# Graph attention on eight cores: masks made in pairs, more groups added by transfers, comparisons between the copies of the projection

**Profiler page.** How to read it: one execution, slowest core, us unless ns; L and a number is a source line. 1 busy time by engine, 2 the same in 40 slices (tenths; PEclk the granted TensorE clock), 3 DMA queues, 4 the chain that set the end, 5 groups by cost and what they waited for, 6 DMA issues and landing times.

```text
span 94.5 us, 2718 instructions; the slowest of 8 cores (92.8 to 94.5 us)
## 1 busy us (share of the span) xinstructions
PE 80.4 (85%) x1115; PEld 76.2 (81%) x1115; DVE 80.0 (85%) x177; ACT 76.2 (81%) x138; POOL 18.3 (19%) x34
## 2 busy tenths in 40 slices
PE   0259999999999999999999999999999999978000
PEld 0237999448989999999999999999999999967000
DVE  0502899689999999999999999999999898767990
ACT  5000879899999999999999999999999999990020
POOL 5989995000000000003300003300002000000000
PEclk9999999999999999999999999999999999999955
DMA  1999999999999999940982005880000730000003
GB/s 52 125 283 354 261 67 69 70 72 71 77 75 73 71 75 70 72 32 0 111 89 29 7 0 55 84 90 0 0 7 0 75 39 7 0 0 7 0 0 111
DMA packets 3180, 6.33 MB, mean 67 GB/s; under 512 B 352, under 2 KB 736, under 8 KB 3168
## 3 DMA queue, kind: packets, MB, share of 16 engines
q0 software_dynamic: 1872, 3.41, 46.9%
q1 hardware_dynamic: 1152, 2.62, 10.3%
q10 hardware_dynamic: 144, 0.13, 0.4%
HBM read 10.88 MB, written 0.26 MB: 118 GB/s over the span
## 4 chain that ended last, share of the span: by engine, by line
ACT 67%; PE 14%; DVE 8%; DMA 5%; issue 2%; SPq 0%; DVEq 0%
ACT xT L307 38%; ACT own_below L307 27%; PE acc L700 9%; DMA xT<-x_t 5%; PE acc L676 2%; PE acc L724 2%; ACT own_parts L321 1%; DVE y L650 1%; ACT features L327 1%; DVE stats L633 1%; DVE heads L614 1%; DVE kmat L403 1%; DVE jmat L495 1%; DVE y L626 1%; DVE own_below L416 1%
## 5 line engine op out<-in xcount | busy, mean ns | idle before, releaser
L724 PE MATMUL acc<-own_parts,kmat 128*128 128x198 bf16 (+1 forms) x592 | 48.0, 235 | 0.5 <-DVE kmat L403 0.3
L724 PEld LDWEIGHTS acc<-own_parts,kmat 128*128 128x128 fp8e4 x592 | 43.6, 96 | 0.9 <-DVE kmat L403 0.9
L307 ACT ACTIVATE xT<-srows,features 128x512 int8<-128x512 f32 x64 | 42.7, 966 | 0.0
L466 DVE TENSOR_TENSOR own_parts<-own_parts 128x528 f32<-128x528 f32 (+2 forms) x32 | 22.6, 705 | 0.4
L307 ACT ACTIVATE own_below<-srows,features 128x512 int8<-128x512 f32 x32 | 22.8, 1129 | 0.0
L724 PE MATMUL acc<-own_parts,edges 128*128 128x99 bf16 x368 | 20.6, 208 | 0.2 <-DVE own_parts L466 0.2
L724 PEld LDWEIGHTS acc<-own_parts,edges 128*128 128x128 fp8e4 x368 | 18.6, 96 | 0.4 <-DVE own_parts L466 0.4
L284 POOL DMA_DIRECT2D kmat<-edges x5 | 4.3, 862 | 53.7 <-PE acc L724 53.7
L403 DVE SCALAR_TENSOR_TENSOR kmat<-edges,xT 128x512 uint32<-128x512 uint32 x16 | 11.0, 685 | 1.5 <-ACT xT L307 1.2
L327 ACT COPY features<-acc 128x396 f32<-128x396 f32 (+1 forms) x11 | 5.0, 481 | 8.3 <-PE acc L700 8.2
L461 DVE TENSOR_TENSOR own_parts<-features,et 128x528 f32<-128x528 f32 (+2 forms) x16 | 11.3, 704 | 0.2 <-ACT et L338 0.2
(11 more groups left out here) (68 smaller groups left out, 42.2 us busy)
## 6 DMA issues: line engine op xcount, KB each, us to landing
edges<-adj_t POOLq DMA_DIRECT2D x8, 256.0 KB, 20.9
xT<-x_t SPq DMA_DIRECT2D x3, 512.0 KB, 7.2
kmat<-edges POOLq DMA_DIRECT2D x5, 256.0 KB, 4.4
xT<-x_t SPq DMA_DIRECT2D x2, 256.0 KB, 4.7
y<-x_own SPq DMA_DIRECT2D x1, 256.0 KB, 8.7
wts<-weights SPq DMA_DIRECT2D x1, 129.0 KB, 2.1
out<-y ACTq DMA_DIRECT2D x1, 128.0 KB, 2.0
out<-y SPq DMA_DIRECT2D x1, 128.0 KB, 2.1
```

Source lines behind the costliest of these rows:

```text
L307: nc.scalar.activation(below[g % CSLOTS][:, i * ROWS:(i + 1) * ROWS].bitcast(i8), srow[h] if h else s_negative[:, :], ACT.Sign, bias=t[:, ...
L466: ins = nc.vector.tensor_tensor(sides[:, :, :, part, :], sides[:, :, :, part - 1, :], upper[:, :, :, part - 1, :, 1], ALU.subtract)
L724: return nc.tensor.matmul(sums(h, j)[:, of], masks[:, cols].bitcast(fp8), parts16[h % VSLOTS][:, b * GT + i, 1::2][:, of], start=b == 0 an ...
```

**Old kernel.**

| What | Value |
|---|---|
| runs | 95.59, 96.2, 96.31 us, median 96.2 us |
| profiled execution, span of the slowest core | 94.5 us (cores 92.8 to 94.5 us) |
| busy over the span | PE 80.4, DVE 80.0, ACT 76.2, POOL 18.3 us |
| busy from 50 to 60 us | PE 10.00, DVE 9.96, ACT 10.00 us |
| products with edges, 99 columns | 368, 20.6 us busy, 56 ns each |
| products with `kmat`, 198 or 99 columns | 592, 48.0 us busy |
| transfers `edges` into `kmat` | 5 of 256 KB, 4.4 us to landing |

**Reference program.**

```
ht = (x @ W) split in 4 heads of 32 columns
src, tgt = ht . a[:32], ht . a[32:]                 # one number per node and head
e = src[n] + tgt[m];  e = e if e >= 0 else 0.01 * e
e = e where adj[n, m] > 0, else -9e15
h = softmax(e, over m) @ ht                          # 4096 x 4096 for each head
out = layernorm(x + h)                               # x is 4096 x 128
```

**Modification.** The mask instruction takes two groups at once for groups 2 to 27, and `kmat` has 16 slots instead of 8. Both halves of `below` lie in one tensor, into which x is first loaded. Eleven groups instead of five are added by transfers, and the four by exclusive or are the last four. Three comparisons move from VectorE's set to ScalarE between copies 1, 4 and 7, and VectorE takes three later ones. The sums over x stand elsewhere. 29 dummy products go ahead of the projection, where there were none. The splits of head 2 take 16 tiles instead of 8. The side work of VectorE (`s` a split step, `c` a conversion of edges, `r` a read of sums, the other letters the combination) is put elsewhere.

```diff
-    CSLOTS, KSLOTS, JSLOTS, VSLOTS = 16, 8, 2, 3
+    CSLOTS, KSLOTS, JSLOTS, VSLOTS = 16, 16, 2, 3
-    last_of = [place_of[h, G - 1] for h in range(H)]
-    run_tiles += [(2, n * 8, n * 8 + 8) for n in range(4)] + [(3, 0, 16), (3, 16, 32)]
+    run_tiles += [(h, first, first + 16) for h in range(2, H) for first in (0, 16)]
-    XOR_GROUPS = (13, 28, 30, 31)
-    ADDED_GROUPS = {9: 13, 11: 15, 16: 20, 18: 22, 24: 28}
-    BESIDES = {0: "ssssc", 1: "scsss", 2: "ss", 3: "sss", 4: "ss", 5: "scs", 6: "ccs", 7: "ss", 9: "cs", 10: "ss",
-               11: "s", 12: "sss", 13: "cs", 14: "sss", 15: "srr", 17: "sr", 18: "s", 19: "s", 20: "srss", 21: "ssm",
-               22: "d", 23: "sas", 24: "si", 25: "r", 26: "s", 27: "qsr", 28: "y", 29: "mdai"}
-    BY_VECTOR = tuple(place_of[0, n // GT] * GT + n % GT for n in range(20))
+    PAIRS = tuple(range(2, 28, 2))
+    UNITS = [(g, g + 1) if g in PAIRS else (g,) for g in range(ALLG) if g - 1 not in PAIRS]
+    XOR_GROUPS = (28, 29, 30, 31)
+    ADDED_GROUPS = {9: 15, 10: 14, 11: 15, 17: 21, 18: 23, 19: 24, 21: 25, 23: 27, 24: 28, 26: 29, 27: 29}
+    last_of = [max([place_of[h, G - 1]] + [at for g, at in ADDED_GROUPS.items() if GROUPS[g][0] == h]) for h in range(H)]
+    BESIDES = {0: "scs", 1: "ss", 2: "ssscssscsss", 4: "scsss", 6: "sscscss", 8: "s", 10: "ss", 12: "scss", 14: "sssrsr",
+               16: "rr", 18: "sm", 20: "dsa", 22: "sisq", 24: "yss", 26: "s", 28: "rr", 29: "md", 30: "ai"}
+    HEAD_0_AHEAD, ACT_AHEAD_AFTER = 23, (1, 4, 7)
+    BY_VECTOR = tuple(place_of[0, n // GT] * GT + n % GT for n in (0, *range(1 + len(ACT_AHEAD_AFTER), HEAD_0_AHEAD)))
...
-    SUM_AFTER = {0: 0, 1: 1, 5: 2, FILLS - 1: 3}
-    LAST_SUM_AT, TOTAL_AT = 3, 4
-    WARM, HOLE, IDLE = 0, 6, 6
+    SUMS_AHEAD = 2
+    SUM_AFTER = {3: 2, 6: 3, FILLS - 1: 4}
+    TOTAL_AT = 4
+    WARM, HOLE, IDLE = 29, 6, 6
...
+            for n in range(SUMS_AHEAD):
+                sum_nodes(n)
             for p in range(FILLS):
                 act.wait_ge(proj_filled, p + 1)
...
+                if p in ACT_AHEAD_AFTER:
+                    compare(own_tiles.pop(0))
                 if p in SUM_AFTER:
                     sum_nodes(SUM_AFTER[p])
...
-                if g == LAST_SUM_AT:
-                    sum_nodes(len(SUMS) - 1)
...
+            def make_k(unit):
...
+                if last >= KSLOTS:
+                    dve.wait_ge(group_summed, max(read_for_good(g - KSLOTS) for g in unit if g >= KSLOTS) + 1)
+                dve.wait_ge(below_ready, by_act_before((last + 1) * GT))
...
+                nc.vector.scalar_tensor_tensor(kmat[:, first % KSLOTS:first % KSLOTS + count, :].bitcast(u32),
+                                               of_edges, MINUS_BITS,
+                                               below_slots[:, slots[0]:slots[-1] + 1:step_of, :].bitcast(u32),
+                                               ALU.bitwise_or, ALU.bitwise_and).then_inc(k_ready, count)
...
-            keep_busy(WARM)
-
+            keep_busy(WARM // 2)
             pe.wait_ge(amask_ready, 1)
...
+            keep_busy(WARM - WARM // 2)
             pe.wait_ge(wsrc_ready, 1)
```

More of the change, by code:

```diff
@@ L67, in graph_attention_residual_norm @@
     place_of = {group: g for g, group in enumerate(GROUPS)}
-    last_of = [place_of[h, G - 1] for h in range(H)]
     below_slot = [g // 2 if g % 2 == 0 else OWN_CSLOTS + (g // 2 + 1) % (CSLOTS - OWN_CSLOTS) for g in range(CSLOTS)]
-    run_tiles = [(h, first, end) for first, end in ((0, 4), (4, 8), (8, 16), (16, 24), (24, 32)) for h in range(2)]
-    run_tiles += [(2, n * 8, n * 8 + 8) for n in range(4)] + [(3, 0, 16), (3, 16, 32)]
+    CONVERTED = tuple((k, k + 1) for k in range(G))
+    RUN_CUTS = (0, 4, 8, 16, 24, 32)
+    run_tiles = [(h, first, end) for first, end in zip(RUN_CUTS, RUN_CUTS[1:]) for h in range(2)]
+    run_tiles += [(h, first, first + 16) for h in range(2, H) for first in (0, 16)]
     TINY = float(2.0 ** -100)
@@ L139, in graph_attention_residual_norm @@
         wts = sb("wts", [P, 2 * F + 2], fp32)
-        xT = sb("xT", [P, N], fp32)
         y = sb("y", [P, NT, F], fp32)
         edges = sb("edges", [P, G, GC], u8)
-        own_below = sb("own_below", [P, OWN_CSLOTS, GC], u8)
+        below_slots = sb("below_slots", [P, CSLOTS, GC], u8)
         kmat = sb("kmat", [P, KSLOTS, GC], u8)
@@ L173, in graph_attention_residual_norm @@
         warmed = sb("warmed", [P, 1], fp32)
+        xT = below_slots[:, OWN_CSLOTS:CSLOTS, :].rearrange("p s c -> p (s c)").bitcast(fp32)
         xoT = xT[:, 0:ROWS]
@@ L182, in graph_attention_residual_norm @@
         a_cols = wts[:, 2 * F:2 * F + 2]
-        late_below = xT[:, :].bitcast(u8).rearrange("p (s c) -> p s c", c=GC)
-        below = [own_below[:, i, :] if i < OWN_CSLOTS else late_below[:, i - OWN_CSLOTS, :] for i in below_slot]
+        below = [below_slots[:, i, :] for i in below_slot]
         parts = [own_parts[:, v, :, :].rearrange("p t c -> p (t c)") for v in range(VSLOTS)]
@@ L296, in compare @@
                         act.wait_ge(scores_copied, 1)
+                if k == own_tiles_after_projection:
+                    act.wait_ge(proj_read, FILLS)
+                elif k < own_tiles_after_projection:
+                    act.wait_ge(proj_read, (b * GT + i) // PER + 1)
                 if k == first_late:
@@ L313, in _ @@
             first_late = next(k for k in own_tiles if below_slot[k // GT] >= OWN_CSLOTS)
+            own_tiles_after_projection = own_tiles[len(ACT_AHEAD_AFTER)]
             def sum_nodes(n):
@@ L329, in _ @@
                     proj_read, 1)
+                if p in ACT_AHEAD_AFTER:
+                    compare(own_tiles.pop(0))
                 if p in SUM_AFTER:
                     sum_nodes(SUM_AFTER[p])
-            act.wait_ge(proj_read, FILLS)
             for _ in range(EARLY):
@@ L383, in _ @@
                 [P, H - 1, P])).then_inc(wsrc_ready, 1)
[L385 to L406, removed]
+            def convert(first, end):
+                for k in range(first, end):
+                    dve.wait_ge(adj_in[k], 16)
+                nc.vector.tensor_scalar(edges[:, first:end, :].bitcast(u32), edges[:, first:end, :].bitcast(u32), EDGE_SHIFT,
+                                        EDGE_BITS, ALU.logical_shift_right, ALU.bitwise_and).then_inc(adj_converted, end - first)
@@ new lines, in make_k @@
+            def make_k(unit):
+                first, last, count = unit[0], unit[-1], len(unit)
+                chunks_of = [GROUPS[g][1] for g in unit]
+                slots = [below_slot[g % CSLOTS] for g in unit]
+                dve.wait_ge(adj_converted, chunks_of[-1] + 1)
+                if last >= KSLOTS:
+                    dve.wait_ge(group_summed, max(read_for_good(g - KSLOTS) for g in unit if g >= KSLOTS) + 1)
+                dve.wait_ge(below_ready, by_act_before((last + 1) * GT))
+                if by_vector_before((last + 1) * GT) > by_vector_before(first * GT):
+                    dve.wait_ge(below_by_vector, by_vector_before((last + 1) * GT))
+                if count == 1 or chunks_of[0] < chunks_of[-1]:
+                    of_edges = edges[:, chunks_of[0]:chunks_of[-1] + 1, :].bitcast(u32)
+                else:
+                    of_edges = edges[:, chunks_of[0], :].bitcast(u32).unsqueeze(1).broadcast_to([P, count, GC // 4])
+                step_of = slots[-1] - slots[0] if count > 1 else 1
+                nc.vector.scalar_tensor_tensor(kmat[:, first % KSLOTS:first % KSLOTS + count, :].bitcast(u32),
+                                               of_edges, MINUS_BITS,
+                                               below_slots[:, slots[0]:slots[-1] + 1:step_of, :].bitcast(u32),
+                                               ALU.bitwise_or, ALU.bitwise_and).then_inc(k_ready, count)
@@ L427, in copy_s @@
                     "p j h -> p h j")).then_inc(s_copied, 1)
+            own_fills = list(OWN_FILLS)
             for k in BY_VECTOR[:BEFORE_TMAX]:
-                if k in OWN_FILLS:
-                    copy_s(OWN_FILLS.index(k))
+                while own_fills and k >= own_fills[0]:
+                    copy_s(OWN_FILLS.index(own_fills.pop(0)))
                 compare(k)
@@ L445, in _ @@
             by_vector_left = list(BY_VECTOR[BEFORE_TDIFF:])
-            convert(0)
+            convert(*CONVERTED[0])
             dve.wait_ge(et_ready, 1)
@@ L510, in _ @@
             split_step()
-            make_k(0)
+            make_k(UNITS[0])
             def sum_parts(h, i):
@@ L550, in _ @@
             left = {what: [slice(0, 2), slice(2, 3)] for what in "mdaiqy"}
[L551 to L557, removed]
+            chunks, banks_left = list(CONVERTED[1:]), [(h, i) for h in range(H - 1) for i in range(HEAD_BANKS)]
+            for unit in UNITS[:-1]:
+                if unit[0]:
+                    make_k(unit)
+                for g in unit:
+                    if by_xor(g):
+                        make_j(g)
+                if TOTAL_AT in unit:
```

(6 more changed lines are left out.)

**Effect.** Run time went up by 2.2%.

The changed kernel takes 98.5 us (median of six runs, 97.43 to 100.12) against 96.04 us before (median of six runs, 95.59 to 96.51). The ratio is 1.0225, 95% interval 1.0169 to 1.0281: slower by about 2.2 us. The profiled execution took 98.37 us; its slowest core spans 96.7 us, the others 94.3 to 96.2 us. The ratios leave out executions in which a group of cores was slower at a lower mean clock (in the kernel before too, two or more cores then ran near 0.82) or that took over 1.5% longer than the fastest of their kernel.

A forecast was written before the change was run, and what follows sets the result against it. ScalarE was taken as the chain from 20 us to the end of the mask work, with TensorE and VectorE almost as full. 96.2 - 3.7 + 1.0 = 93.5 us; expected 93.3 us, 91.6 to 95.6 us eight times in ten.

The forecast's parts named there:

- The last comparison should come 3 to 3.7 us earlier: ScalarE: sum of 1.04 us and three comparisons (1.7 us) move earlier, first copies gain about 1.3 us; fuller projection counts against.
- The term for the start: Projection on TensorE: 29 dummy products ahead bring first copies, 1.34 us apart, towards the later 0.68 us; about 1.3 us.
- Thirteen pairs and six joined split steps save 3.0 us: VectorE: joining two 528-element instructions (0.705 us each) into one of 1056 (1.254 us) saves 0.156 us, 19 times.
- TensorE saves 3.8 us with six more groups that read 99-column masks: TensorE: six more groups read masks instead of edges and masks, about 0.6 us each, 3.8 us; it can follow.
- I add 1 us to the tail: TensorE behind the last comparison: deferred additions of groups 24, 26, 27 and four exclusive-or groups in the last five groups.
- The sum, 96.2 - 3.7 + 1.0 us: Whole kernel: earlier last comparison and longer tail give 93.5 us, with 93.3 us the likeliest.
- The rival named: Paired masks and a VectorE block starve TensorE, transfers for 26 and 27 land late: about 97.5 us; slower by over 1%: 0.07.
- the block of eleven steps behind groups 2 and 3: Part of the slower case: this VectorE block, with paired masks, starves TensorE; no size of its own.

**Why the prediction was wrong.**

The main cause of the slower kernel: transfers that add edges to masks come too close together near the end. TensorE waits for the last two 2.24 us on the slowest core (had each landed in the 4.4 us of before, some 0.3 us would be left, an estimate from their issue times), and on four of the eight cores of the profiled execution it then runs at half its clock for some 3 us, 1.23 us more. With these two results read behind later products, and nothing else changed, the median core (the median span of all cores that ran at their usual clock, over all executions) took 93.9 us, against 95.25 us for the changed kernel and 93.3 us before: 1.35 of 1.95 us. The 0.6 us that are left are less than what the later start costs: in that variant the first product of the groups comes 1.3 us later than before. The same two late reads, together with one conversion of edges moved behind the masks that it held up, took the median core of the kernel without dummy products from 94.6 to 92.7 us on another chip, where the kernel before has 93.5 us.

Point by point:

- "The last comparison should come 3 to 3.7 us earlier": it came 1.9 us earlier (80.5 against 82.4 us, medians of the cores). The run of comparisons did get 2.8 us shorter, as summed (a 1.04 us sum and three comparisons of 0.58 us). The term for the start was wrong: dummy products ahead of the projection were to give 1.3 us and group 0 started 0.9 us later. They do bring the first copies closer (0.99 us apart instead of 1.34 us on the slowest cores), but fifteen of them stand in the way of the score product, which starts 2.0 us behind the product of the weights instead of 1.0 to 1.5 us (seven of eight cores), and it still takes 2.02 to 2.04 us on all cores but one (1.70 us there), where it took 2.04 to 2.08 us before. With the dummies taken out alone, group 0 starts at 22.0 us, about the same. ScalarE's copies, sums and comparisons fill the projection: from the first copy to the end of the last it is 8.6 us instead of 8.2 us, medians. The whole of the later start isn't explained by this.
- "Thirteen pairs and six joined split steps save 3.0 us": right for each instruction, a pair took 1.217 us instead of 1.372 us; VectorE as a whole was busy 2.0 us less. It didn't follow where it waited: 1.12 us for a chunk of edges that had not arrived, ahead of masks that TensorE waited for.
- TensorE saves 3.8 us with six more groups that read 99-column masks, and "can follow": full groups follow each other every 2.18 us and the cheaper ones take 1.47 us, so the products shrank by 6 x 0.71 = 4.3 us. But TensorE stood for transfers 3.65 us on the slowest core (1.41, 0.70 and 1.54 us), and with only the five former transfers and no such wait the kernel was as slow, ratio 1.020.
- "I add 1 us to the tail": this is the step that failed most. From ScalarE's last comparison to the last product it was 3.6 us before (median) and 7.9 us after, 4.3 us more. The term counted deferred products and exclusive-or groups, and gave the transfers no time; they stood in its rival alone. Eight of them fall into the last stretch and keep the DMA engines at a share of 1.00 from 66 to 78 us; the last two land 5.5 and 6.5 us after their issue on the slowest core, where a transfer took 4.4 us before, and 2.4 us apart, and on four cores the clock falls behind the wait. With the two results read later the tail was 5.9 us. It isn't all due to these waits: with only the five former transfers in the changed kernel it was 7.9 us as well, with no such wait but with the products of the kernel before.
- The sum, 96.2 - 3.7 + 1.0 us, took the upper end of its own 3 to 3.7 us. The two terms missed by 1.8 us (last comparison) and 3.3 us (tail), some 5 us together: the last product came 2.1 us later instead of 2.7 us earlier.
- The rival named, late transfers for groups 26 and 27, was the right one, at 97.5 us; measured were 98.5 us. Its other half, the block of eleven steps behind groups 2 and 3, cost TensorE only a wait of 0.31 us for the mask of group 4 (0.72 us on one core). A chance of 0.07 for a slower kernel was too small for a change that laid two transfers just ahead of the end.

On the slowest cores the account is this: from the first to the last product of the groups it was 65.05 us before (21.93 to 86.98) and 67.68 us after (21.77 to 89.45), 2.6 us more. Products give -4.3 us, waits for transfers +3.65 us, the clock +1.2 us, waits for masks +0.9 us (1.2 against 0.3 us); the 1.2 us that are left are small gaps that weren't followed up.

The Trainium skill, "DMA: Bandwidth & Descriptors", section "Rules for kernel authors", tells to issue a transfer early and to wait for its semaphore late. The kernel that reads the two results behind later products does just the second half of it, and the wait fell from 2.24 us to 0.15 us (slowest core of each).

**What to carry to other kernels.**

Work that is moved from an engine to transfers has a rate as well as a latency: count how many transfers fall into the stretch, and compare their bytes with what the queue moves, before taking the landing time of a lone one. A wait near the end is paid at once, and it can be paid again by a lower clock, as on four of eight cores here; put independent products between the end of a transfer and its reader. In an engine that works in order, each step placed early for convenience (a conversion of late data, a read of sums) holds back everything behind it; check for each what it waits for.

**What the runs showed that was not expected.**

- A wait of 1.53 us at the same place and of the same length brought the clock down on four of eight cores (5.38 instead of 4.15 us to the end) and left it up on the other four. With the dummies ahead of the projection taken out, waits of 1.73 to 1.75 us there brought it down on none of eight. So what decides whether the clock falls isn't shown by these runs. The Trainium skill, "TensorE: Matmul & The Clock Gate", section "What's actually happening", says that the point at which the clock is released varies from run to run; here it is the drop that differs, and between cores of one execution.
- 29 dummy products ahead of the projection (1.67 and 1.76 us) didn't speed up the first score product on seven of eight cores: 2.02 to 2.04 us with them, 2.04 to 2.08 us without. On one core it took 1.70 us. The fills behind it were closer, by 0.35 us on the core shown.
- Taking back two of the added groups removed a wait of 2.24 us for transfers and saved almost nothing (ratio 1.019): in that kernel VectorE stands 4.57 us for sums of TensorE, which in the changed kernel it waits for 1.63 us, and its last masks come late.
